# Row weights and sums prepared inside the cross stage, and row tiles transferred in pairs with two buffers

## The edit

In the last batch of the cross stage `wo` and the first third of `W_qkv` are loaded and split into the memory of the cross weights, the sums of the first 28 batches are inverted and stored, and the middle third of `W_qkv` is loaded. The cross stage no longer waits at its end for its last stores; the sums of the last 4 batches are inverted between row tiles. VectorE takes the remainder of the values after the next peak instead of before it, and the loads of the queries go from ScalarE's queue to SyncE's, between the stacks of keys. In the rows stage the loads of attention and inverses and the stores of q and k are of two tiles (256 columns), with two buffers; the input rows, the stored residual, the values and the similarity also have two buffers. VectorE does the first join, the similarity now comes before the split of the attention, and the set-up is spread out behind the first tile.

```diff
+    def load_weights(self, engine, n, weights):
+        engine.dma_start(self.raw_weights, weights.rearrange("(k p) n -> p k n", p=P)).then_inc(self.raw_in[n], 16)
...
+VW = 2 * HD + 2
+BLOCK = 4 * S
+EARLY = ROWS // BLOCK - 1
...
+INVERT_AT, ROW_FROM = 3, 6
+QUERIES_BEFORE_KEYS = (1, 3)
...
-    plan = [piece for piece in front_plan() if with_next or piece[0] != "split"]
+    plan = [piece if with_next or piece[0] != "split" else ("row", piece[1], 0) for piece in front_plan()]
...
+        elif h == INVERT_AT:
+            plan.append(("invert", 0, 0))
+        elif 0 <= h - ROW_FROM < KT:
+            plan.append(("row", KT + h - ROW_FROM, 0))
...
+                    if n in QUERIES_BEFORE_KEYS:
+                        half = QUERIES_BEFORE_KEYS.index(n)
+                        sp.wait_ge(scores_full, b * H + (half + 1) * H // 2)
+                        stack_queries(sp, b + 1, half)
...
-            shared.load_wo(sp, wo)
+            shared.load_weights(sp, 0, wo)
             body(B - 2, False)
+            sp.wait_ge(stored, 48 * EARLY * 4)
+            for a in range(EARLY):
+                sp.dma_start(sums[a * H:(a + 1) * H, :], prob_sums[:, a * BLOCK:(a + 1) * BLOCK]).then_inc(sums_in, 16)
+            sp.wait_ge(cross_w.row_lo, KT)
+            shared.load_weights(sp, 1, w_qkv[:, 0:D])
+            sp.wait_ge(sums_done, 1)
+            for a in range(EARLY):
+                sp.dma_start(inverses[:, a * BLOCK:(a + 1) * BLOCK], sums[a * H:(a + 1) * H, :]
+                             ).then_inc(cross_w.inv_stored, 16)
+            sp.wait_ge(cross_w.row_lo, 2 * KT)
+            shared.load_weights(sp, 2, w_qkv[:, D:2 * D])
             store_mix(B - 1)
-            sp.wait_ge(stored, 48 * B)
...
+            pool.wait_ge(ct_lo_done, B * KT)
+            for n in range(2):
+                for k in range(KT):
+                    pool.wait_ge(cross_w.row_hi, n * KT + k + 1)
+                    pool.tensor_tensor(cross_w.lo[n][:, k, :], shared.raw_weights[:, k, :], cross_w.hi[n][:, k, :],
+                                       ALU.subtract).then_inc(cross_w.row_lo, 1)
...
+                elif kind == "row":
+                    n, k = divmod(i, KT)
+                    if k == 0:
+                        act.wait_ge(shared.raw_in[n], 16)
+                    act.activation(cross_w.hi[n][:, k, :], shared.raw_weights[:, k, :], ACT.Copy
+                                   ).then_inc(cross_w.row_hi, 1)
...
-                    if with_next and i % (H // 2) == H // 2 - 1:
-                        stack_queries(act, b + 1, i // (H // 2))
...
+                elif kind == "invert":
+                    dve.wait_ge(sums_in, 16 * EARLY)
+                    dve.reciprocal(sums[:], sums[:]).then_inc(sums_done, 1)
...
+                held = None
                 for kind, i, part in batch_plan(with_next):
+                    if kind == "values" and part == PARTS[kind] - 1 and i < CT - 1:
+                        held = (kind, i, part)
+                        continue
                     emit(kind, i, part, b, not first)
+                    if held and kind == "peak":
+                        emit(*held, b)
+                        held = None
...
-        raw = [shared.raw_wo] + [m.sb(f"raw{i}", [P, KT, D])[:] for i in range(1, 4)]
-        w_hi = [m.sb(f"w_hi{i}", [P, KT, D], F32R) for i in range(4)]
-        w_lo = [m.sb(f"w_lo{i}", [P, KT, D], F32R) for i in range(4)]
+        raw = {2: shared.raw_weights, 3: m.sb("raw3", [P, KT, D])[:]}
+        w_hi = cross_w.hi + [m.sb(f"w_hi{i}", [P, KT, D], F32R) for i in range(2, 4)]
+        w_lo = cross_w.lo + [m.sb(f"w_lo{i}", [P, KT, D], F32R) for i in range(2, 4)]
...
+        parts = [m.sb(f"parts{i}", [P, 3, KT, 2 * P]) for i in range(2)]
...
+            def load_mix(buf, cols, rows, landed):
                 for n in range(2):
-                    src = mix_parts[n].rearrange("(k p) n -> p k n", p=P)[:, :, bass.ds(t * P, P)]
-                    sp.dma_start(parts[:, n, :, :], src).then_inc(a_in, 16)
-            def load_inverses(t):
+                    src = mix_parts[n].rearrange("(k p) n -> p k n", p=P)[:, :, rows]
+                    sp.dma_start(parts[buf][:, n, :, cols], src).then_inc(landed, 16)
+            def load_inverses(buf, cols, rows, landed):
                 for j in range(HPT):
-                    src = inverses.rearrange("(k a) n -> a k n", a=HPT)[j:j + 1, :, bass.ds(t * P, P)]
-                    sp.dma_start(parts[j * HD:(j + 1) * HD, 2, :, :], repeated(src, 0, HD)).then_inc(a_in, 16)
-            def load_parts(t):
-                load_mix(t)
-                load_inverses(t)
-            load_mix(0)
-            load_weights(1)
-            sp.dma_start(value_bias[:], bv.rearrange("(k p) -> p k", p=P), allow_slow_non_contiguous=True
-                         ).then_inc(consts_in, 16)
-            sp.wait_ge(sums_done, 1)
-            sp.dma_start(by_row(inverses), sums[:]).then_inc(inv_stored, 16)
-            sp.wait_ge(inv_stored, 16)
-            load_inverses(0)
-            sp.dma_start(gate[:], row_of(g_xattn, P)).then_inc(consts_in, 16)
-            sp.dma_start(gate_bias[:], row_of(bo, P)).then_inc(consts_in, 16)
-            sp.dma_start(ffn_gate[:], row_of(g_ffn, P)).then_inc(consts_in, 16)
-            sp.dma_start(ffn_bias[:], row_of(b_proj, P)).then_inc(consts_in, 16)
-            sp.dma_start(guide[:], repeated(g_info[0, 0:1, :], 0, P)).then_inc(consts_in, 16)
-            sp.dma_start(x_rows[:], x[0:P, :]).then_inc(x_in, 16)
-            load_weights(2)
-            load_weights(3)
+                    src = inverses.rearrange("(k a) n -> a k n", a=HPT)[j:j + 1, :, rows]
+                    sp.dma_start(parts[buf][j * HD:(j + 1) * HD, 2, :, cols], repeated(src, 0, HD)).then_inc(landed, 16)
+            def load_pair(u):
+                width = min(2 * P, ROWS - u * 2 * P)
+                rows = slice(u * 2 * P, u * 2 * P + width)
+                load_mix(u % 2, slice(0, width), rows, a_in[u % 2])
+                load_inverses(u % 2, slice(0, width), rows, a_in[u % 2])
+            load_mix(0, half(0), slice(0, P), first_in)
+            sp.wait_ge(cross_w.inv_stored, 16 * EARLY)
+            load_inverses(0, half(0), slice(0, P), first_in)
+            sp.dma_start(x_rows[0][:], x[0:P, :]).then_inc(x_in[0], 16)
+            sp.dma_start(raw[3], w_qkv[:, 2 * D:3 * D].rearrange("(k p) n -> p k n", p=P)).then_inc(w_in, 16)
+            sp.dma_start(guide[:], repeated(g_info[0, 0:1, :], 0, P)).then_inc(guide_in, 16)
+            sp.dma_start(ffn_bias[:], row_of(b_proj, P)).then_inc(ffn_bias_in, 16)
+            load_mix(0, half(1), slice(P, 2 * P), a_in[0])
+            load_inverses(0, half(1), slice(P, 2 * P), a_in[0])
+            load_pair(1)
...
+            load_x(1)
+            load_x(2)
             store_x1(0)
             sp.wait_ge(a_joined, 2)
+            load_pair(2)
+            for t in range(TILES):
+                if t and (t - 1) % 2:
                     store_qk(t - 1)
+                if t + 3 < TILES:
+                    load_x(t + 3)
+                if t + 1 < TILES:
+                    store_x1(t + 1)
+                if t % 2 and t + 5 < TILES:
+                    if (t + 5) // 2 == LATE_PAIR:
+                        sp.wait_ge(last_stored, 16)
                     sp.wait_ge(a_joined, t + 3)
+                    load_pair((t + 5) // 2)
                 store_values(t)
+                if t == 0:
+                    sp.wait_ge(cross_w.mix_stored, 48 * B)
+                    sp.dma_start(last_sums[:], prob_sums[:, EARLY * BLOCK:ROWS]).then_inc(sums_in, 16)
+                if t == 2:
+                    sp.wait_ge(sums_done, 1)
+                    sp.dma_start(inverses[:, EARLY * BLOCK:ROWS], last_sums[:]).then_inc(last_stored, 16)
             store_qk(TILES - 1)
...
+            def split_qk(t):
+                u = t // 2
+                if t % 2 == 0 and u >= 2:
+                    act.wait_ge(qk_stored[u % 2], 64 * (u // 2))
...
                 queries(t, before > 0)
+                query_root(t)
                 keys(t)
                 if more_attn:
                     split_attn(t + 2)
-                query_root(t)
-                values(t, before > 0)
+                values(t)
...
                 residual(t + 1, True)
+                similarity(t, query_sums(t))
                 if more_attn:
                     split_attn(t + 2)
-                similarity(t, query_sums(t), before > 0)
...
+            step.done(dve.memset(eps[:], EPS))
+            dve.wait_ge(value_bias_in, 16)
+            join_attn(dve, 0, False)
             split_attn(0)
+            gate_the_bias()
             split_weights(2)
             residual(0, False)
+            guide_squares()
             split_weights(3)
+            unit_guide()
             split_attn(1)
             body(0, 0)
             body(1, 1)
-            for t in range(2, TILES - 2):
+            body(2)
```

(120 more changed lines are left out.)

183 lines of the change are left out of this document (71 added, 112 removed).

## The computation

```
n  = layernorm(x)
q, k, v = n @ wq + bq, ctx @ wk + bk, ctx @ wv + bv          # 16 heads
a  = softmax(q k^T) v                                        # cross attention, 100 x 722 per head
x1 = x + tanh(g_xattn) * (a @ wo + bo)
qkv = layernorm(x1) @ W_qkv
sim = mean over heads of cos(q, g_info[0])                   # scaled to 0..1 by the min and max over all rows
pos = sim > 0.9                                              # two classes of rows; 5 register rows see both
out = x1 + tanh(g_ffn) * (masked_self_attention(qkv, pos) @ W_proj + b_proj)
```

## Baseline

| stretch of the span, us | what runs | TensorE busy, us | VectorE busy, us | granted clock | DMA share |
|---|---|---|---|---|---|
| 150 to 1850 (1700 us) | cross stage | 1686.60 | 1225.98 | 1.00 | 0.50 |
| 1916 to 1985 (69 us) | end of cross, start of rows | 25.00 | 35.14 | 0.68 | 0.38 |
| 2080 to 2200 (120 us) | rows | 115.13 | 81.08 | 1.00 | 1.04 |
| 2200 to 2320 (120 us) | rows, to the last tiles | 108.89 | 73.65 | 0.97 | 0.88 |
| 2320 to 2436 (116 us) | start of self attention | 71.89 | 47.52 | 0.72 | 0.89 |

### Profiler output for the unedited kernel

How to read it: one execution, slowest core, us unless ns; L and a number is a source line. 1 busy time by engine, 2 the same in 40 slices (tenths; PEclk the granted TensorE clock), 3 DMA queues, 4 the chain that set the end, 5 groups by cost and what they waited for, 6 DMA issues and landing times. The chain is left out here.

```text
span 2696.9 us, 48346 instructions
## 1 busy us (share of the span) xinstructions
PE 2529.0 (94%) x17376; PEld 2264.4 (84%) x17376; DVE 1813.2 (67%) x2867; ACT 1335.7 (50%) x2995; POOL 379.1 (14%) x276
## 2 busy tenths in 40 slices
PE   7899999999999999999999999999579999489999
PEld 7888998989999899898989989999467777388887
DVE  7467776777777777777767777767566665356665
ACT  3344555545554455554555545554334443255564
POOL 0311111111111111111111111111033333000000
PEclk9999999999999999999999999999889999679999
DMA  7655455554455445454445544545279999789994
GB/s 221 198 127 123 126 122 124 128 124 126 118 128 133 119 126 124 122 132 120 126 121 125 134 118 126 125 119 127 63 170 190 199 190 183 148 175 188 184 188 96
DMA packets 368045, 379.91 MB, mean 141 GB/s; under 512 B 128076, under 2 KB 275436, under 8 KB 367852
## 3 DMA queue, kind: packets, MB, share of 16 engines
q1 hardware_dynamic: 316732, 357.13, 56.9%
q10 hardware_dynamic: 51120, 20.11, 3.5%
HBM read 162.57 MB, written 72.57 MB: 87 GB/s over the span
## 5 line engine op out<-in xcount | busy, mean ns | idle before, releaser
L688 DVE TENSOR_TENSOR c_parted<-c_prob,c_parted 128x600 fp32r<-128x600 f32 x512 | 400.8, 783 | 391.1 <-ACT c_prob L631 391.1
L802 PE MATMUL c_mix<-c_parted,c_v 128*66 128x200 f32 (+1 forms) x3072 | 545.8, 268 | 1.3 <-DVE c_parted L688 1.3
L787 PE MATMUL c_pair<-c_q_stack,c_k_stack 100*128 100x100 f32 (+1 forms) x3072 | 523.0, 228 | 17.3 <-DVE c_parted L688 15.9
L787 PEld LDWEIGHTS c_pair<-c_q_stack,c_k_stack 100*128 100x128 f32 (+1 forms) x3072 | 512.2, 184 | 25.3 <-ACT c_prob L631 15.4
L627 ACT ACTIVATE c_parted<-c_pair 128x600 fp32r<-128x600 f32 x512 | 344.5, 673 | 303.3 <-PE c_pair L787 284.9
L674 DVE TENSOR_REDUCE c_peak<-c_pair 100x1 f32<-100x724 f32 x512 | 450.2, 905 | 29.9 <-PE c_pair L749 18.6
L802 PEld LDWEIGHTS c_mix<-c_parted,c_v 128*66 128x66 f32 (+1 forms) x3072 | 414.0, 138 | 3.5 <-issue 1.1
L609 ACT ACTIVATE c_v<-c_work 128x512 fp32r<-128x512 f32 x192 | 115.6, 602 | 463.6 <-PE c_work L91 463.6
L631 ACT ACTIVATE c_prob<-c_pair 128x600 f32<-128x600 f32 x512 | 342.0, 668 | 0.0
L749 PE MATMUL c_pair<-c_k_stack,c_q_stack 96*100 96x362 f32 x1024 | 259.4, 334 | 3.7
L1477 ACT ACTIVATE s_prob<-s_scores,s_shift 106x100 f32<-106x100 f32 x512 | 169.7, 364 | 131.4 <-DVE s_shift L1544 131.3
(11 more groups left out here) (179 smaller groups left out, 5306.6 us busy)
## 6 DMA issues: line engine op xcount, KB each, us to landing
c_k_stack<-c_k_hi SPq DMA_DIRECT2D x1024, 90.2 KB, 2.1
e_stage<-in_ctx SPq DMA_DIRECT2D x32, 1444.0 KB, 6.3
c_k_stack<-c_k_lo SPq DMA_DIRECT2D x512, 90.2 KB, 2.2
c_q_stack<-q_parts ACTq DMA_DIRECT2D x186, 100.0 KB, 3.2
mix_parts<-c_mixed SPq DMA_DIRECT2D x64, 200.0 KB, 3.0
r_parts<-mix_parts SPq DMA_DIRECT2D x50, 256.0 KB, 4.0
s_q_stack<-qk_parts SPq DMA_DIRECT2D x16, 800.0 KB
s_k_stack<-qk_parts SPq DMA_DIRECT2D x16, 800.0 KB
```

The source lines that it names most:

```text
L688: dve.tensor_tensor(p[:, :, 1, :], prob[i % 2][:], p[:, :, 0, :], ALU.subtract).then_inc(p_lo_done, 1)
L787: return pe.matmul(pair[i % 2][0:r, t // (CT // 2), col:col + S], k_stack[:, i, t * P:t * P + r], q_stack[:, i, :], start=True, stop=True)
L802: return pe.matmul(mix[g % 2][0:VW, at * 2 * S:(at + 1) * 2 * S], v[0:r, t, i, :], parted[i % PR][0:r, t, :, :].rearrange("p a s -> p (a s)"),
```

## A guess before measuring

TensorE was taken to bound the kernel: idle between stages, its own work plus waits in rows, weight-load waits in cross. Savings of 20 - 2 + 20 + 12 = 50 us gave 2653 us, range 2615 to 2688 us.

## Measured

The kernel now needs 2.5% less time.

The changed kernel took 2637.28 us (median of 4 runs, 2629.7 to 2642.74) beside 2702.08 us for the kernel before (4 runs, 2697.5 to 2709.46): a ratio of 0.9747 with a 95% interval of 0.9719 to 0.9775, or 65 us less. The forecast was 2653 us, 2615 to 2688 us. The profiled span is 2627.7 us where it was 2696.9 us.

A forecast was written before the change was run, and what follows sets the result against it.

The forecast's parts named there:

- passage from cross to rows: Between the stages: TensorE's idle time falls from 31.52 to 12 to 14 us, first turned row after 10 us; about 20 us saved.
- rows, 24 tiles: Rows stage: longer transfers and second buffers take off at most 1.2 us a tile, or 29 us; 20 us counted.
- cross batches: Cross stage: taking the values' remainder after the next peak shortens weight-load waits, ScalarE loses DMA issues; 12 us of roughly 30.
- added work in the last batch: Last cross batch: the added splits cost ScalarE some 2 us.
- the 20 us out of at most 29: Rows stage: 20 us counted of at most 29 us, because the short waits for the remainders stay.
- the term of 12 us: Cross stage: 12 us counted of roughly 30 us of peak weight-load waits, because VectorE's work is only moved.
- The strongest way to the other side: Cross stage: queries' loads before keys and delayed remainders hold up TensorE 2 us a batch, 64 us; kernel about 2731 us.

## Looking back

### Why the prediction was right

The forecast was 50 us less, in three places, all of them time in which TensorE waits. (Its sum is 2 us off: 2705 less 50 is 2655 us and not 2653 us.) The kernel became 65 us faster, and the three places are the right ones; two of the terms were too small. What the trace gives for each:

| where | forecast, us | measured, us |
|---|---|---|
| passage from cross to rows | -20 | -18.7 (15.9 idle, 2.8 to the first turned rows) |
| rows, 24 tiles | -20 | -26.3 |
| cross batches | -12 | -35.6 (about 20 from VectorE's order, the rest irregular) |
| added work in the last batch | +2 | about +1, within the scatter |

**The main cause** of the 65 us is that TensorE's waits went at three places, each worth some 16 to 26 us. In the cross stage VectorE subtracts the values' remainder after the next peak (the largest score) and not before it: with that alone put back, the cross stage grew by 19.8 us. Between the stages the set-up was moved ahead or behind: TensorE's pause fell from 31.5 to 15.7 us. In the rows the similarity goes ahead of the split of a later tile's attention, and second buffers go with it: with the old order alone put back, the 24 tiles took 330.6 us in place of 305.1 us.

**The passage.** The forecast's step was to leave on TensorE's path only the barrier, one tile's loads, a join, a split, the projection and the residual, with 12 to 14 us of idle time and 10 us to the first turned rows. The trace shows 15.65 us and 9.3 us, so the idle time was put 2 to 4 us too low and the sum came close. This part wasn't tested by a run of its own; it is read from the traces, where the pause is 31.5 us in both profiles with the old set-up and 15.6 to 15.9 us in all six with the new one.

**The rows.** The bound was the right one: TensorE's own work of 12.6 us a tile, from the starts of its products. The changed kernel comes round every 12.7 us, so nearly all that could be won was won. The step that failed is the 20 us out of at most 29, on the ground that short waits for the remainders would stay. They didn't, since they came from VectorE's place in the queue: the remainder stood behind a wait for the rounded attention, not yet needed, of 3.5 us a tile in the kernel before. With the old order put back into the changed kernel that wait was 2.7 us a tile, and two instructions of the similarity, now beside GpSimd's join of the attention's parts, took 1.6 us a tile more.

The forecast credited longer transfers and second buffers and did not name the order, so that its term came near the measured 26.3 us is in part luck: with the old order, what it names took 0.8 us off. The runs part these. The 24 tiles took 331.4 us with the old order and single buffers, 325.3 us with only the new order, 330.6 us with only the new transfers and buffers, and 305.1 us with both; cut back to transfers of one tile, with the new order and buffers, they took 308.3 us. So the gain needs order and buffers together, and of it the longer transfers are 3 us at most. Put into the kernel before, the new order removed its wait and met others: ScalarE waited 28.9 us in 16 tiles for the store of q and k, where it had been 18.9 us, and VectorE was busy 21 us longer in 220 us, beside GpSimd's instructions. The runs did not separate which of the second buffers is needed, nor the earlier loads from them, nor the waits from the longer instructions.

The Trainium skill, in "DMA: Bandwidth & Descriptors", section "Specifications", gives 512 bytes as the least transfer for line rate. The traces agree as far as they go: runs of 512 bytes (one tile) moved 199 GB/s in this stage and runs of 1024 bytes 209 GB/s, with the DMA engines busy throughout in both. No experiment moves them in shorter pieces, so the least itself is not tested.

**The cross stage.** The step that failed is the term of 12 us. A wait of 30.6 us was read for the peaks, and under half of it, 12 us, was counted because VectorE's work is only moved. Moved was enough for 19.8 us: the regular batch went from 55.66 to 55.03 us, and with the remainder put back it was 55.65 us again. The second part, the loads of the queries issued by ScalarE, was named and given no price. Back on ScalarE's queue they cost 7.5 us in one profile, at irregular batches. The kernel before lost 15.9 us beyond its regular batches in the profile behind these numbers and its cross stage only 5.9 us in another, so some 10 of the 35.6 us can be scatter between executions. The runs' times don't show this part: with the loads back on ScalarE the kernel gained 55 us in place of 65 on the kernel before, with intervals that overlap.

The strongest way to the other side was that loads in front of the keys would hold up TensorE by 2 us a batch. No sign of it is in the trace: the longest batch of the changed kernel took 55.06 us.

**The last batch.** It is 7.5 us longer in the profile of the changed kernel, and that is not the added splits: without them it was 34.1 us in place of 35.1 us. The granted clock was 0.51 in this stretch with and without them, and 1.00 in the profile of the kernel before; another profile of the old cross stage had 0.56 and 34.1 us too. The forecast has no term for the clock; the profile of the kernel before was the only one of eight that kept the full level here.

### What to carry to other kernels

An engine's queue is served in order, so a wait for something that isn't urgent delays all that stands behind it. Look at what the engine that TensorE waits for was itself waiting for just before, put the urgent work ahead of that wait, and give the results a second buffer: here the new order gained 6.1 us with single buffers and 25.5 us with two. Compare also the durations of the moved instructions, since a new place can set them beside another engine's work. A wait at every turn of a loop, even of half a microsecond, is worth its count: 62 seen waits of at most 0.5 us, 30.6 us in sum, were 20 us of time.

### What the runs showed of the hardware

In the scores of the last cross batch, where TensorE has short pauses, it ran for over 25 us either at full clock (granted 1.00) or at half (0.51), with the same products. At full clock its records covered 17.32 of 26 us, at half clock 29.20 of 32 us: a product with the values was recorded with 0.39 us in place of 0.27 us, and the pauses shrank. The Trainium skill, in "TensorE: Matmul & The Clock Gate", Part 1, says that the point at which the clock changes varies between runs of one kernel. The traces agree that it varies, and show more: the two levels (1.2 and 2.4 GHz) each held for most of the last batch of the same cross stage, which took 34.1 us at the lower and 27.6 us at the upper, and no run here tells why.

A full DMA share was no sign of a DMA bound: it was 1.04 where TensorE never waited, and 0.99 where it waited in almost every tile.

Some of VectorE's instructions took longer where their records lie beside GpSimd's: a product of two 128x512 tiles 1.48 us in place of 0.71 us, and one of only 128x16 elements 1.01 us in place of 0.18 us, ending as GpSimd's instruction ended (2114.76 and 2114.73 us). Not all did: a reduction of 128x512 took 1.07 us in place of 1.04. No run here varies GpSimd's work alone, so that it is the cause is read from the overlap.
